# A vision block on one core: value matmuls and logits in 64x64 tiles, a new order of the fills, and more PSUM banks in the first and the last block

### What does this kernel compute?

```python
y = relu(batchnorm(einsum('oc,bchw->bohw', conv1_w, x) + conv1_b))      # 16 channels
wdyn = einsum('ok,bkhw->bohw', conv2_w, y) + conv2_b                    # 9 taps for each pixel
h = einsum('bckhw,bkhw->bchw', unfold(x), wdyn).reshape(b, h * w, c)
...
n = layernorm(h); Q, K, V = n @ Wq + bq, n @ Wk + bk, n @ Wv + bv
h = h + softmax(Q @ K.T / 8) @ V
...
xf = layernorm(h)
idx = argmax(xf @ router_w.T + router_b)                                # one of 32 experts
hid = relu(xf @ W1[idx] + b1[idx])                                      # 16 wide
out = h + relu(hid @ W2[idx] + b2[idx])
```

### What does the change do?

- `pz` (value projection) and `lg` (router logits) were four 128-row matmuls each with a block-diagonal weight; they become 16 matmuls on 64x64 tiles each, with the plain weight. The logits are copied out of PSUM by ScalarE now, not by VectorE, and the search for the best expert follows as a VectorE stage of its own.
- The plan: `fin` of a block moves from group 8 to group 2, `xt` from 9 to 8, `g` from 12 (shared with `hid1`) to 9, `cv` from 5 to 4; `cc` and `cv` of block 3 move from ahead of block 0's attention into its groups 1 and 2; `g` of block 5 moves from the end of block 1 to the start of block 2.
- Block 0: `c1` gives its 32 rows four times over, so that consecutive taps run in different row groups of the array, and the nine taps rotate through six PSUM banks (four of `scores`, two of `z_ps`) where they had two. The power steps and `aw` follow the taps, in `z_ps`. ScalarE loads its table ahead of the first activation.
- Last block: `hid1`, `hid2` and `o2` have banks of their own (`scores` and `z_ps`), and VectorE drains the upper half of each hidden stage while ScalarE drains the lower.

```diff
-BOTH = ("cc", "cv", "g", "pz", "hid", "o2", "xt", "yt", "ot", "fin")
 NONE = ("sum", "pow", "aw")
-NSEM = 4
+USUAL, FIRST_TAP, TAP_PLACES, LAST = 0, 1, 6, {"hid1": 7, "hid2": 8, "o2": 9}
+PLACES = 10
...
+    first = "tap0 tap1 tap2 tap3 tap4 tap5"
     return {
-        -1: [*at(0, "c1 tap0 tap1 pow0 aw tap2 pow1 tap3 pow2"), *at(1, "cc"), *at(0, "tap4 pow3 tap5 pow4"),
-             *at(1, "cv"), *at(0, "tap6 pow5 tap7 tap8 xt"), *at(3, "cc"), *at(0, "g"), *at(3, "cv")],
+        -1: [*at(0, "c1 " + first), *at(1, "cc cv"),
+             *at(0, "tap6 tap7 tap8 pow0 aw pow1 pow2 pow3 pow4 pow5 xt g")],
         0: at(1, "sum0 sum1 sum2"),
+        1: at(3, "cc"),
+        2: at(3, "cv"),
...
-    return {3: at(m, "pz"), 6: at(m, "yt"), 7: at(m, "lg"), 8: at(m - 1, "fin"), 10: at(m, "ot"),
+    return {2: at(m - 1, "fin"), 3: at(m, "pz"), 6: at(m, "yt"), 7: at(m, "lg"), 10: at(m, "ot"),
...
-    return merged({1: at(j, "cv"), 0: at(i, "sum0"), 2: at(i, "sum1")}, behind(0),
-                  {4: at(i, "sum2"), 8: at(j, "sum0 sum1"), 9: at(i, "xt"), 12: at(i, "g"), 13: at(j, "sum2"),
-                   16: at(j, "xt g")})
+    return merged({0: at(i, "sum0"), 1: at(j, "cv"), 2: at(i, "sum1"), 4: at(i, "sum2")}, behind(0),
+                  {8: [*at(i, "xt"), *at(j, "sum0 sum1")], 9: at(i, "g"), 12: at(j, "sum2"), 16: at(j, "xt")})
 def usual_groups(n):
     i, j = n + NQ, n + NQ + 1
-    pair = at(j, "cc"), at(j, "cv")
-    ahead = {1: pair[0], 5: pair[1]} if j in PAIRED else {}
-    return merged(ahead, {0: at(i, "sum0"), 2: at(i, "sum1"), 4: at(i, "sum2")}, behind(n - 1),
-                  {9: at(i, "xt"), 12: at(i, "g")})
+    ahead = {1: at(j, "cc"), 4: at(j, "cv")} if j in PAIRED else {}
+    return merged({0: at(NQ + 1, "g")} if n == 2 else {}, ahead,
+                  {0: at(i, "sum0"), 2: at(i, "sum1"), 4: at(i, "sum2")}, behind(n - 1),
+                  {8: at(i, "xt"), 9: at(i, "g")})
...
-class Banks:
+class Places:
     def __init__(self, plan):
-        self.sem, self.nth, self.earlier, self.before_block = {}, {}, {}, []
-        held, count = [None] * NSEM, [0] * NSEM
+        self.of, self.nth, self.earlier, self.before_block = {}, {}, {}, []
+        held, count = {}, [0] * PLACES
         for groups in plan:
             self.before_block.append(list(count))
             for g in sorted(groups):
                 for fill in groups[g]:
                     if fill.startswith(NONE):
                         continue
-                    mine = self.places(fill)
-                    count[mine[0]] += 1
-                    self.sem[fill], self.nth[fill] = mine[0], count[mine[0]]
-                    self.earlier[fill] = list(dict.fromkeys(held[k] for k in mine if held[k]))
-                    for k in mine:
-                        held[k] = fill
-    @staticmethod
-    def places(fill):
-        if fill.startswith("tap"):
-            return (2 + int(fill[3]) % 2,)
-        return (0, 1) if fill.startswith(BOTH) else (0,)
+                    name, i = split(fill)
+                    k = FIRST_TAP + int(name[3:]) % TAP_PLACES if name.startswith("tap") else USUAL
+                    if i == BLOCKS - 1:
+                        k = LAST.get(name, USUAL)
+                    count[k] += 1
+                    self.of[fill], self.nth[fill], self.earlier[fill] = k, count[k], held.get(k)
+                    held[k] = fill
...
-        banks = [both[:, 0, :], both[:, 1, :], z_ps[:, 0, :], z_ps[:, 1, :]]
+        score_banks = [scores[:, c, :].rearrange("p (u n) -> p u n", u=2) for c in range(2)]
+        place = [both, *(score_banks[c][:, u, :] for c in range(2) for u in range(2)), z_ps[:, 0, :], z_ps[:, 1, :],
+                 *score_banks, z_ps]
...
+                    wait_drained("tap4@0")
+                    T.matmul(z_ps[0:DB, 0, 0:DB], centred_qk[:, 0, :], centred_qk[:, 1, :], start=True,
...
-                    T.matmul(scores[:, 1, 0:128], wqk[:, 0, :], wqk[:, 1, :], start=True,
+                    wait_drained("tap5@0")
+                    T.matmul(z_ps[:, 1, 0:128], wqk[:, 0, :], wqk[:, 1, :], start=True,
                              stop=True).then_inc(a_written, 1)
                 if name.startswith(NONE):
                     return
                 wait_free(full)
-                k = banks_of.sem[full]
-                mine, done = banks[k], filled[k]
+                k = places.of[full]
+                mine, done = place[k], filled[k]
                 par, q = i // NQ % 2, i % NQ
                 if name == "c1":
                     pe.wait_ge(x_first_loaded, 32)
-                    T.matmul(mine, keep["w1c"], xin[:, 0, 1:BT + 1, :], start=True, stop=True).then_inc(done, 1)
+                    T.matmul(mine[:, 0, :], keep["w1c"], xin[:, 0, 1:BT + 1, :], start=True, stop=True).then_inc(done, 1)
                 elif name.startswith("tap"):
                     t = int(name[3:])
                     if t == 0:
                         pe.wait_ge(once_loaded, 16)
                         wait_drained("c1@0")
-                    T.matmul(mine, load["w2c"][0:32, t * 128:(t + 1) * 128], conv1_first[:, :], start=True,
+                    rows = slice(32 * (t % 4), 32 * (t % 4) + 32)
+                    T.matmul(mine, load["w2c"][rows, t * 128:(t + 1) * 128], conv1_first[rows, :], start=True,
...
-                    for p in range(2):
-                        for j in range(2):
-                            jj = 2 * p + j
-                            last = T.matmul(both[:, p, j * 130:(j + 1) * 130], z_sb[:, jj * 128:(jj + 1) * 128],
-                                            wv_w[:, :], start=True, stop=True)
+                    for j in range(BT // 2):
+                        for c in range(2):
+                            for h in range(2):
+                                last = T.matmul(both[rows_of(h), c, j * 65:(j + 1) * 65],
+                                                z_sb[rows_of(c), j * 128 + h * 64:j * 128 + h * 64 + 64],
+                                                wv_w[rows_of(c), c * 65:(c + 1) * 65], start=True, stop=True)
                     last.then_inc(done, 1)
                 elif name == "lg":
                     wait_drained(f"yt@{i}")
                     for j in range(BT // 2):
-                        last = T.matmul(mine[:, j * 64:(j + 1) * 64], y_t[:, j * 128:(j + 1) * 128],
-                                        router_w[:, :], start=True, stop=True)
+                        for r in range(2):
+                            for h in range(2):
+                                last = T.matmul(both[rows_of(h), r, j * E:(j + 1) * E],
+                                                y_t[rows_of(r), j * 128 + h * 64:j * 128 + h * 64 + 64],
+                                                router_w[rows_of(r), :], start=True, stop=True)
...
+                    if i == BLOCKS - 1 and f == FT - 1:
+                        pe.wait_ge(upper_hidden, 1)
+                    cols = [slice(f * 128 + 64 * c, f * 128 + 64 * c + 64) for c in range(2)]
                     for r in range(2):
                         for c in range(2):
-                            T.matmul(both[rows_of(c), r, :], mask_w[rows_of(r), f * 128 + 64 * c:f * 128 + 64 * c + 64],
-                                     onehot_t[rows_of(r), :], start=True, stop=False)
+                            T.matmul(mine[rows_of(c), r, :], mask_w[rows_of(r), cols[c]], onehot_t[rows_of(r), :],
+                                     start=True, stop=False)
                     for r in range(2):
                         for c in range(2):
-                            last = T.matmul(both[rows_of(c), r, :], w1[rows_of(r), f * 128 + 64 * c:f * 128 + 64 * c + 64],
-                                            y_t[rows_of(r), :], start=False, stop=True)
+                            last = T.matmul(mine[rows_of(c), r, :], w1[rows_of(r), cols[c]], y_t[rows_of(r), :],
+                                            start=False, stop=True)
                     last.then_inc(done, 1)
                 elif name == "o2":
                     for part in range(2):
                         for r in range(2):
-                            T.matmul(both[rows_of(r), r, :], b2_parts[rows_of(r), part, :], onehot_t[rows_of(r), :],
+                            T.matmul(mine[rows_of(r), r, :], b2_parts[rows_of(r), part, :], onehot_t[rows_of(r), :],
                                      start=(part == 0), stop=False)
                     for f in range(FT):
                         wait_drained(f"hid{f}@{i}")
+                        if i == BLOCKS - 1:
+                            pe.wait_ge(upper_hidden, f + 1)
                         for h in range(2):
                             for r in range(2):
-                                last = T.matmul(both[rows_of(r), h, :], w2[rows_of(h), f, :], hidden[rows_of(h), f, r, :],
```

(128 more changed lines are left out.)

13 lines of the change are left out of this document (7 added, 6 removed).

### What does the profiler show before the change?

One profiled execution on the slowest core, in us unless ns is written; L12 is line 12 of the kernel. 1 busy time (PEld: TensorE's weight loads), 2 busy tenths in 40 slices (PEclk: granted clock), 3 DMA queues, 4 the chain that ended last, 5 costly groups with the idle time before them and its releaser, 6 DMA issues.

```text
span 1236.2 us, 28064 instructions
## 1 busy us (share of the span) xinstructions
PE 1156.3 (94%) x12122; PEld 464.9 (38%) x12122; DVE 496.5 (40%) x1130; ACT 623.8 (50%) x664; POOL 10.1 (1%) x36
## 2 busy tenths in 40 slices
PE   7698999999999999999999999999999999999965
PEld 2133434333343433434343333434334333434431
DVE  4882774518072452707245170724403030313131
ACT  1255555555555455555555555554555555554611
POOL 3000000000000000000000000000000000000000
PEclk9999999999999999999999999999999999999986
DMA  5543231201214120121212012121000000000000
GB/s 139 120 114 89 70 89 27 63 2 31 57 28 98 27 61 1 32 58 28 60 28 55 10 34 54 27 62 27 10 2 10 1 2 10 1 10 1 10 1 18
DMA packets 11886, 48.42 MB, mean 39 GB/s; under 512 B 2462, under 2 KB 2590, under 8 KB 11372
## 3 DMA queue, kind: packets, MB, share of 16 engines
q1 hardware_dynamic: 11756, 46.53, 15.8%
HBM read 41.77 MB, written 4.75 MB: 38 GB/s over the span
## 4 chain that ended last, share of the span: by engine, by line
PE 68%; DVE 20%; DVEq 4%; issue 4%; ACT 2%; DMA 2%; SPq 0%; ACTq 0%
PE z_ps L583 26%; PE scores L573 24%; PE both L556 5%; DVEq L803 4%; PE both L543 4%; DVE hres L861 4%; DVE tap_product L856 2%; PE both L448 1%; PE z_ps L473 1%; DVE tap_product L828 1%; DVE tap_product L826 1%; DVE stat L824 1%; DVE stat L830 1%; DMA filter_ring<-filters 1%; ACT hidden L729 1%
## 5 line engine op out<-in xcount | busy, mean ns | idle before, releaser
L736 ACT ACTIVATE probs<-scores 128x1024 f32<-128x1024 f32 x480 | 465.4, 1021 | 472.7 <-PE scores L573 472.7
L573 PE MATMUL scores<-g_t,keys_t 64*64 64x512 f32 x4096 | 506.1, 592 | 3.1 <-issue 2.9
L583 PE MATMUL z_ps<-probs,keys 64*64 64x512 f32 x4096 | 506.6, 593 | 0.2 <-DVE z_sb L1013 0.2
L573 PEld LDWEIGHTS scores<-g_t,keys_t 64*64 64x64 f32 x4096 | 170.3, 134 | 281.8 <-issue 275.7
L583 PEld LDWEIGHTS z_ps<-probs,keys 64*64 64x64 f32 x4096 | 160.7, 133 | 230.3 <-issue 204.6
L946 DVE COPY o_sb<-both 128x512 f32<-128x512 f32 x16 | 11.1, 692 | 487.0 <-PE both L556 487.0
L861 DVE TENSOR_TENSOR hres<-hres,tap_product 128x504 f32<-128x504 f32 (+1 forms) x128 | 88.0, 688 | 10.8 <-issue 0.5
L856 DVE SCALAR_TENSOR_TENSOR tap_product<-filter_ring,w,xin 128x504 f32<-128x504 f32 (+1 forms) x120 | 89.0, 742 | 6.1 <-DMA filter_ring<-filters 2.2
L729 ACT ACTIVATE hidden<-both 128x1024 f32<-128x1024 f32 x64 | 65.5, 1023 | 10.0 <-PE both L543 10.0
L543 PE MATMUL both<-y_t,w 64*64 64x512 f32 x512 | 70.0, 618 | 0.0
L556 PE MATMUL both<-hidden,w 64*64 64x512 f32 x512 | 66.2, 604 | 0.0
(11 more groups left out here) (113 smaller groups left out, 542.9 us busy)
## 6 DMA issues: line engine op xcount, KB each, us to landing
filter_ring<-filters SPq DMA_DIRECT2D x90, 384.0 KB, 5.4
out_dram<-out_sb SPq DMA_DIRECT2D x32, 128.0 KB, 2.4
xin<-x_dram SPq DMA_DIRECT2D x6, 528.0 KB, 7.4
hidden<-once_dram SPq DMA_DIRECT2D x1, 930.0 KB, 12.8
hidden<-once_dram SPq DMA_DIRECT2D x1, 576.0 KB, 4.5
filters<-filters_sb SPq DMA_DIRECT2D x30, 18.0 KB
xin<-x_dram SPq DMA_DIRECT2D x1, 384.0 KB, 6.2
xin<-x_dram SPq DMA_DIRECT2D x1, 368.0 KB, 7.3
```

The lines of the kernel that those rows point to most:

```text
L573: last = T.matmul(scores[rows_of(h), c, r * 512:(r + 1) * 512], keys_t[rows_of(r), n // NQ % 2, g * 128 + 64 * h:g * 128 + 64 * h + 64], g ...
L583: last = T.matmul(z_ps[rows_of(c), h, :], keys[rows_of(h), n // NQ % 2, 2 * g + r, :], probs[rows_of(h), (2 * g + c) % RING, r * 512:(r + ...
L736: A.activation(probs[:, unit % RING, :], scores[:, c, :], ACT.Exp, scale=SCALE if n else first_scale[:, 0:1]).then_inc(probs_ready, 1)
```

### What were the times without the change?

| | before |
|---|---|
| time, median of 3 (lowest to highest) | 1241.97 us (1240.64 to 1242.17) |
| time of the profiled execution; its span | 1238.29 us; 1236.2 us |
| PE busy | 1156.3 us (94%) |
| ACT busy | 623.8 us (50%) |
| DVE busy | 496.5 us (40%) |
| chain that ended last | PE 68%, DVE 20%, DVEq 4%, issue 4% |
| score matmuls L573, 64x64 tiles, x4096 | 506.1 us |
| weighing matmuls L583, 64x64 tiles, x4096 | 506.6 us |
| expert matmuls L543 and L556 | 70.0 and 66.2 us |

### What was predicted before the run?

It took TensorE's in-order queue, with every wait in a fill paid, to set the time in the steady blocks; gains of 9 (ten blocks) + 7 (blocks 12 to 15) + 6 (opening) + 7 (end) = 29 us gave 1213 us, range 1203 to 1223.

### Faster or slower?

Run time went down by 3.1%.

| | before | changed |
|---|---|---|
| median, lowest to highest (4 runs each) | 1241.5 us (1240.64 to 1242.17) | 1203.07 us (1202.22 to 1204.59) |
| profiled execution; its span | 1238.29; 1236.2 us | 1203.22; 1201.3 us |
| PE, ACT, DVE busy | 1156.3, 623.8, 496.5 us | 1115.2, 626.6, 490.8 us |

The ratio is 0.9692, with a 95% interval of 0.9675 to 0.9709: 38 us faster by the medians.

What follows compares the result with a forecast made beforehand.

Steps and rivals of the forecast that it cites:

- TensorE saves 1.8 us a block by the small tiles: Value matmuls and logits on 64x64 tiles: 1.1 and 0.7 us saved a block, 1.8 x 16 = 29 us of TensorE work.
- late start: Delay before the large tile of the value matmuls, counted within the 1.1 us a block estimated as saved there.
- In ten blocks VectorE gives half of it back: Ten blocks: about 2 us stall at value matmuls, 2 at the keys' transpose; some 0.9 us kept each, 9 us.
- Block 1, put at nothing: Block 1 was forecast to give 0 us.
- the wait for VectorE's logits would not go: TensorE's 13.6 us wait for VectorE's logits stays, as VectorE drains the final transpose only behind the second filter sum.
- The wait ahead of g goes with one group a fill: TensorE's 12.6 us wait for the hidden drain ahead of g goes with one group a fill.
- The opening keeps 6 of 11 us: Concurrent taps in six banks and early table load bring 11 us; cc and cv of block 3 delay filters; 6 kept.
- The last block gains 7 us: Last block: three of four hidden drains between fills go, 4 us; logits, value matmuls and earlier final transpose give 3.
- three handovers: Last block: hidden drains of 1.03 us with handover stand between fills four times; other banks remove three, 4 us.
- The term for the stages before the first hidden matmul, put at 3 us: Last block: logits, value matmuls and the earlier final transpose give 3 us more.

### Why the prediction held, and which of its steps missed

The forecast was 1213 us (1203 to 1223) against a measured 1203.07, inside the range by 0.07 us: 29 us of gain forecast, 38 by the medians and 34.9 between the two traces. That it lies inside at all is luck, as two of the four executions were below 1203. The direction and the places were right, but one cause was missed altogether and one was half missed.

**Main cause of the outcome.** No single part made the 34.9 us. Three parts make most of it: in the ten blocks with filter sums (2 to 11), ScalarE instead of VectorE copies the logits (10.9 us by itself: with the old tiles and the old order put back, the ten blocks took 709.9 us against 720.8 before and 708.8 changed); in the last block, separate banks and a shared drain, with the higher granted clock that comes with them (9.3 us: 19.75 to 10.44 from the first hidden matmul to the end of `o2`); and the 64x64 tiles in the four blocks without filter sums (1.51 us a block, 6.0 in all). The opening adds 5.0 us in this trace, and 3.0 to 5.8 us in the seven traces that share its program.

**"TensorE saves 1.8 us a block by the small tiles": right in kind, sized a little high.** In blocks 12 to 15, where nothing else binds, putting the old tiles back cost 1.51 us in every block. The term of 1.8 was too large because its late start was read from the slower kind of block. A 128-row matmul among 64x64 ones does start late. But in the block used, where the value matmuls began 2.20 us after the start of the score matmuls ahead of them (640.16 to 642.36) and other fills began after 1.72, those score matmuls took 2.27 us. Five of the fifteen blocks were of that kind (2.12 to 2.20 us); in the other ten, blocks 12 to 15 among them, the score matmuls took 1.90 or 1.93 and the value matmuls began after 1.82 to 1.86, and the logits of that same block began after 1.83 (656.84 to 658.67). So the usual late start is 0.11 us and not 0.48, and 0.63 and 0.60 us of shorter hold with twice 0.11 make 1.45 of the 1.51. In both kinds of block the 128-row matmul began 0.07 us ahead of the end of the group before it. The Trainium skill, "TensorEngine Tiling (Array Packing)", section Tiling Modes, says that changing the tiling mode drains TensorE; these late starts agree with it.

**"In ten blocks VectorE gives half of it back": near in size, by the wrong account.** I expected the wait for VectorE's logits to be replaced by 2 us ahead of the value matmuls and 2 us ahead of the keys' transpose. They came where I said, but smaller: 1.1 and 1.6 us a block as a mean of the ten (11.2 and 15.9 us in all), for 27.1 us of waits where 24.5 stood before. These blocks kept 1.2 us each and not 0.9, or 1.0 by the traces of three other kernels with the same blocks. Tiles at 1.5 us a block less 2.6 us of added waits do add up to this gain, but that sum names the wrong cause: with the old tiles put back the ten blocks lost only 0.3 to 0.5 us each, because the waits shrank as TensorE had more to do, from 27.1 to 18.4 us. Block 1, put at nothing, gained 1.0 us here and 2.7 in those three.

**The step that failed is what I never priced: who drains the logits.** I said that the wait for VectorE's logits would not go and would only move. Before, VectorE copied them out of the shared banks, but it came to them only after the sums, two normalisations and the keys; TensorE's next fill waited for that, 13.6 us in all. ScalarE had only exponentials ahead of the copy: in a block of the changed kernel it made it at 647.75 us, 3.65 us before VectorE came to the logits. Moving the copy there, with tiles and order as before, took 10.9 us out of the ten blocks; their waits fell from 24.5 to 14.5 us. I read the new copy in the diff as a detail and credited order and tiles with room that this copy had made.

**"The wait ahead of g goes with one group a fill": it goes, but the order brings nothing.** With the old order put back in the changed kernel the time was 1204.6 us against 1203.1, and the ten blocks 709.1 against 708.8. With the old tiles the new order was even a loss: 713.7 us against 709.9 in the ten blocks, 784.7 against 782.4 in blocks 1 to 11. The 11.4 us of that wait (ten blocks) are real, but the new order pays as much for them: its waits sum to 27.1 us there, those of the old order to 24.5. The final transpose now stands behind VectorE's second filter sum and in front of the value matmuls on which VectorE's own chain waits. Draining it ahead of that sum was no way out: it made the kernel 9.7 us slower, at a lower granted clock.

**"The opening keeps 6 of 11 us": right, a little high.** The last tap's product came 10.2 us earlier. VectorE began the sums 9.6 us earlier, then waited 4.03 us for the filters of block 2, whose store had moved behind the cv fill inside block 0. With that fill put back ahead of the attention, the wait was gone from the trace. The end of block 0 came 4.95 us earlier.

**"The last block gains 7 us": the handovers were right, the clock was missed, and the size was short by 3.4.** I took three handovers off, 4 us, and left the matmuls as long as they were. But with the 1.1 us gaps gone they ran at the full clock from the third stage on: a hidden stage 1.07 us instead of 2.35, `o2` 3.93 instead of 5.76. With the banks of before and harmless matmuls in the gaps, the stretch fell from 20.6 to 15.3 us with every wait for banks still there: those 5.3 us, the clock's, are half of the 10.4 that the last block gained. The term for the stages before the first hidden matmul, put at 3 us, measured 1.6 (21.51 us from the copy of `z` before, 19.90 after).

### What carries over to other kernels?

Where fills share banks, look first at who drains each one and what stands ahead of that drain in its engine's queue; moving one short copy to the engine that is free at that moment was worth 10.9 us here, and putting all the tiles back cost 12.0. Undo parts singly and together: in the ten blocks tiles and order looked as if each were worth little, because a third part had already made the room. Before a difference of a microsecond or two between two traces is read, look at the same stretch in other kernels that share its program. And a chain of short matmul stages with small gaps has two prices, the gap and the clock that the gap keeps low.

### What did the runs show of the hardware?

- The granted clock answered to filled gaps. Four hidden stages with gaps of 1.1 us ran at 0.50 throughout (1.2 GHz, 2.35 us each); with the gaps filled by matmuls that nobody reads, or with the gaps gone, the third stage ran at 1.00 (2.4 GHz, 1.10 or 1.08 us). The Trainium skill, "TensorE: Matmul & The Clock Gate", section What's actually happening, says that the throttled state is the default and activity releases it; these runs agree.
- One wait cost more than two of the same sum. In the changed kernel the ten blocks have their waits at two places (up to 1.84 and 2.25 us), 27.1 us in all, and no weighing behind one was slow. With the final transpose drained ahead of the second filter sum they have one wait each, 27.6 us in all; all five waits of 3.1 to 3.2 us and two of the five of 2.2 to 2.6 us were followed by a slow weighing (3.17 us instead of 1.93 in one block, at a granted clock of 0.56), and the kernel was 9.7 us slower, though TensorE's work was the same.
- The same waits can go either way. In one block the changed kernel ran at 1.00 behind a wait of 2.25 us and the weighing took 1.93; in three kernels with the same program there, behind waits of 2.23 to 2.25 us, the weighing took 3.02 to 3.36 (granted clock 0.60 in the one looked at) and the block 1.7 us more. What decides it is left open.
- Matmuls in 64x64 tiles with 32 columns were hardly cheaper to the queue than with 64 or 65: 0.43 us for sixteen of them against 0.46 for either (0.52 for 65 columns behind a wait).
